# Layer-0 attention in steps of three quanta, a later turning in the tail, and another order of weight loads, in a two-layer kernel on eight cores

### Which function is being tuned?

```python
def reference(...):
    x = L0_attn_x                                  # 8 x 2048 x 1024, one batch row per core
    xn = _layernorm(x)
    s = _L0_attn_ref(xn, W1, b1, W2, b2, gamma, beta)
    g = _silu(_L0_ffn_ref(xn, ...))                # light ffn + heavy ffn on 1024 routed tokens
    x = x + s * g
    xn = _layernorm(x)
    s = _L1_attn_ref(xn, Wq, bq, Wk, bk, Wv, bv)   # int8 fake-quantised weights, softmax
    g = _silu(_L1_ffn_ref(xn, ...))                # five ternary matrices
    return x + s * g

def _L0_attn_ref(x, W1, b1, W2, b2, gamma, beta):  # 16 heads of 64
    u, v, q, k = jnp.split(jax.nn.silu(x @ W1 + b1), 4, axis=-1)
    ...
    scores = jnp.einsum('bqhd,bkhd->bhqk', qh, kh)
    attn = jax.nn.silu(scores) / S
    av = jnp.einsum('bhqk,bkhd->bqhd', attn, vh).reshape(B, S, D)
    return _layernorm(av * u, gamma, beta) @ W2 + b2

def _L1_ffn_ref(x, ...):                           # D_IN 1024, D_HID 4096
    h = silu(_tlin(x, w1_w, w1_s)) * _tlin(x, w2_w, w2_s)
    h = gelu(_tlin(h, h1_w, h1_s))
    h = gelu(_tlin(h, h2_w, h2_s))
    return _tlin(h, w3_w, w3_s)
```

### What does the change do?

In layer-0 attention the unit gives way to a step of three quanta: scores of two, contexts of all three quanta of the step before (where a block of 16 key tiles closes among them, only up to the closing one, and the rest at the end of the step), scores of the third, then projections, each now whole: eight matmuls, or for v a bias matmul of both halves first and then sixteen. `pt` has two buffers of three quanta in place of three of two. The side jobs are paced by the step. In the tail, the two turnings of the previous token tile come after the projection, gate and scale of the next one in place of around its projection. In layer 1 each weight load is put into its queue where the slot's last reader is issued, in one fixed order of all loads; the store of a kept weight tile stays at the tile's use.

```diff
-    pt = [big(f"pt{i}", 88 + 4 * i, [128, 2048], BF16) for i in range(3)]
+    pt = [big(f"pt{i}", 88 + 6 * i, [128, 3072], BF16) for i in range(2)]
...
-    bank_of = {}
-    def proj_uqk(p, nm, g, half):
+    def proj_uqk(p, nm, g):
-        if half == 0:
-            bank_of[0] = take()
-            wk("t", ld_wu[p])
-        b = bank_of[0]
-        for c in range(4 * half, 4 * half + 4):
+        b = take()
+        wk("t", ld_wu[p])
+        for c in range(NCH):
             (TN if c < NCH - 1 else TI)(lambda t, c=c, g=g, b=b, p=p, j=j: t.matmul(
                 pb(b), wuqk[p % 2][:, c, j * 128:(j + 1) * 128], xn[:, c, g * 512:(g + 1) * 512],
                 start=(c == 0), stop=(c == NCH - 1)))
-        if half == 0:
-            return
...
-    def proj_v2(p, tp, t2):
-        if t2 == 0:
-            bank_of[0] = take()
-            wk("t", ld_wv[p // 2], ld_b1v)
-        b = bank_of[0]
-        tt = 2 * tp + t2
-        for c in range(NCH):
-            TN(lambda t, c=c, tt=tt, t2=t2, b=b: t.matmul(
-                pb(b)[:, t2 * 256:(t2 + 1) * 256], xn[:, c, tt * 128:(tt + 1) * 128], wv2[:, c, :],
-                start=(c == 0), stop=False))
-        (TN if t2 == 0 else TI)(lambda t, t2=t2, b=b, p=p: t.matmul(
-            pb(b)[:, t2 * 256:(t2 + 1) * 256], ones_bf[0:1, :], b1v_bf[0:1, p * 128:p * 128 + 256],
-            start=False, stop=True))
-        if t2 == 0:
-            return
+    def proj_v2(p, tp):
+        b = take()
+        wk("t", ld_wv[p // 2], ld_b1v)
+        TN(lambda t, b=b, p=p: t.matmul(
+            pb(b).rearrange("p (t n) -> p t n", t=2), ones_bf[0:1, :],
+            b1v_bf[0:1, p * 128:p * 128 + 256].unsqueeze(1).to_broadcast([1, 2, 256]),
+            start=True, stop=False, skip_group_check=True))
+        for t2 in range(2):
+            tt = 2 * tp + t2
+            for c in range(NCH):
+                (TI if t2 == 1 and c == NCH - 1 else TN)(lambda t, c=c, tt=tt, t2=t2, b=b: t.matmul(
+                    pb(b)[:, t2 * 256:(t2 + 1) * 256], xn[:, c, tt * 128:(tt + 1) * 128], wv2[:, c, :],
+                    start=False, stop=(c == NCH - 1), skip_group_check=True))
...
-                        out.append((1, lambda tp=tp, h=h: proj_v2(n, tp, h)))
+                    out.append((1.2, lambda tp=tp: proj_v2(n, tp)))
...
-    pt_free = [None] * 3
+    pt_free = [None] * 2
     wk("s", *k_phaseA, *[tok(st) for st in qxr])
     av_free = [None]
-    pend = []
-    un = [0]
-
-    def av_unit(u):
-        ents, sl, ex = u
-        wk("t", ex)
-        for i, (p, g, tk) in enumerate(ents):
+    def context(quanta):
+        for (p, g, tk), sl, col, ex in quanta:
+            wk("t", ex)
             if tk == 0:
                 wk("t", av_free[0])
             for h in range(2):
-                (TI if h == 1 else TN)(lambda t, p=p, tk=tk, sl=sl, i=i, h=h: t.matmul(
+                (TI if h == 1 else TN)(lambda t, p=p, tk=tk, sl=sl, col=col, h=h: t.matmul(
                     psP[64 * h:64 * h + 64, 6, :],
                     v2[(p // 2) % 2][:, tk, (p % 2) * 128 + 64 * h:(p % 2) * 128 + 64 * h + 64],
-                    pt[sl][:, (2 * i + h) * 512:(2 * i + h + 1) * 512],
+                    pt[sl][:, col + h * 512:col + (h + 1) * 512],
                     start=(tk == 0), stop=(tk == NTT - 1), tile_position=(0, 64 * h), skip_group_check=True))
             if tk == NTT - 1:
                 wk("v", tok(ct), proj_done[(p, "u", g)])
...
                     au[:, p, 4 * g:4 * g + 4, 0:128], psP[:, 6, :].rearrange("p (t n) -> p t n", t=4), 1.0 / 2048.0,
                     u_p[p % 2][:, g * 512:(g + 1) * 512].rearrange("p (t n) -> p t n", t=4), OP.mult, OP.mult))
                 av_free[0] = au_done[p] = tok(cv)
-        pt_free[sl] = tok(ct)
-
-    def score_unit(which, ents):
+    def scores(step, which, ents):
         base = SETS[which]
-        sl = un[0] % 3
-        un[0] += 1
+        sl = step % 2
         wk("t", set_free[which])
         for i, (p, g, tk) in enumerate(ents):
             if g == 0 and tk == 0:
...
-        sc = tok(ct)
-        if len(pend) >= 2:
-            av_unit(pend.pop(0))
-        wk("s", sc, pt_free[sl])
+        wk("s", tok(ct), pt_free[sl])
...
-        SI(lambda s, sl=sl, n=n, base=base: s.activation(
-            pt[sl][:, 0:n * 1024], psP[:, base:base + 2 * n, :], AF.Silu))
+        o = 2048 * which
+        SI(lambda s, sl=sl, n=n, base=base, o=o: s.activation(
+            pt[sl][:, o:o + n * 1024], psP[:, base:base + 2 * n, :], AF.Silu))
         set_free[which] = tok(cs)
-        pend.append((ents, sl, tok(cs)))
+        return [(e, sl, o + i * 1024, tok(cs)) for i, e in enumerate(ents)]
 
     stream_ = [(p, g, tk) for p in range(8) for g in range(NTG) for tk in range(NTT)]
-    units = []
-    while stream_:
-        n = 2 - len(units) % 2
-        units.append((len(units) % 2, stream_[:n]))
-        stream_ = stream_[n:]
-
-    closes = [any(e[2] == NTT - 1 for e in ents) for _, ents in units]
-    UNIT = 1.72
+    steps = [(stream_[i:i + 2], stream_[i + 2:i + 3]) for i in range(0, len(stream_), 3)]
+    closes = [any(e[2] == NTT - 1 for e in a + b) for a, b in steps]
+    STEP = 3.6
...
-    cur = -1
-    fl = []
-    k = 0
-    for ui, (which, ents) in enumerate(units):
-        if ents[-1][0] > cur:
-            while k < len(fl):
-                fl[k][1]()
-                k += 1
-            cur += 1
-            fl = fills(cur)
-            tot = float(sum(w for w, _ in fl))
-            done = k = step = 0
-        score_unit(which, ents)
-        step += 1
-        while k < len(fl) and done <= tot * (step - 1) / 40.0:
-            done += fl[k][0]
-            fl[k][1]()
-            k += 1
-
-        backlog = max(0.0, backlog - UNIT)
+    def enter(ents):
+        if ents and ents[-1][0] > pair["cur"]:
+            while pair["k"] < len(pair["fl"]):
+                pair["fl"][pair["k"]][1]()
+                pair["k"] += 1
+            pair["cur"] += 1
+            pair["fl"] = fills(pair["cur"])
+            pair["tot"] = float(sum(w for w, _ in pair["fl"]))
+            pair["done"] = pair["k"] = pair["step"] = 0
+    pair = {"cur": -1, "fl": [], "k": 0}
+    due = []
+    for j, (ea, eb) in enumerate(steps + [([], [])]):
+        enter(ea)
+        new = scores(j, 0, ea) if ea else []
+        cut = len(due)
+        for i, q in enumerate(due):
+            if q[0][2] == NTT - 1:
+                cut = i + 1
+        context(due[:cut])
+        enter(eb)
+        if eb:
+            new += scores(j, 1, eb)
+        pair["step"] += 1
+        while (pair["k"] < len(pair["fl"])
+               and pair["done"] <= pair["tot"] * (pair["step"] - 1) / 20.0):
+            w, f = pair["fl"][pair["k"]]
+            pair["done"] += w
+            f()
+            pair["k"] += 1
+        context(due[cut:])
+        pt_free[(j + 1) % 2] = tok(ct)
+        due = new
+        backlog = max(0.0, backlog - STEP)
         room = 12.0
-        for d in range(7):
-            if 0 <= ui + d - 1 < len(closes) and closes[ui + d - 1]:
-                room = UNIT * (d + 1)
+        for d in range(4):
+            if j + d < len(closes) and closes[j + d]:
+                room = STEP * d + 1.0
                 break
         while job is not None:
             if job[1]:
                 idle += 1
-                if idle < job[1]:
+                if idle < (job[1] + 1) // 2:
                     break
                 idle = 0
-            elif len(job) > 2 and (not ring or backlog + job[0] > 1.6):
+            elif len(job) > 2 and backlog + job[0] > 1.7:
                 break
             elif backlog + job[0] > room + 0.6:
                 break
...
-        if ui % 7 == 4:
+                print("side jobs end at step", j, "of", len(steps))
+        if j % 7 in (2, 5):
             cast_next()
...
-    wslot_pos = [0]
-    wslot_done = [(None, None)] * NW
     wstreams = {q: [[stream(f"q{q}w{i}_{j}") for j in range(2)] for i in range(NW)] for q in "gy"}
-    def wslot(q):
-        i = wslot_pos[0] % NW
-        wslot_pos[0] += 1
-        wk(q, *wslot_done[i])
-        return i
...
-    def wide_queue(Qi, nm, j):
-        return "y" if Qi == 0 and nm == "h1" and j < NW else "g"
-    def load_wide(i, Qi, nm, j):
-        q = wide_queue(Qi, nm, j)
+    worder = []
+    for Qi in range(NQ2):
+        worder += [(Qi, "in", j) for j in range(16)]
+        for nm, k in (("h1", 32), ("h2", 32), ("w3", 8)):
+            worder += [(Qi, nm, j) for j in range(k)]
+    wpos = {w: n for n, w in enumerate(worder)}
+    wloads = {}
+    wqueued = [0]
+    def queue_load(free):
+        n = wqueued[0]
+        if n >= len(worder):
+            return
+        wqueued[0] += 1
+        Qi, nm, j = worder[n]
+        i = n % NW
+        q = "y" if n < 16 + NW else "g"
+        wk(q, *free)
+        ws = wstreams[q][i]
+        if nm == "in":
+            ld = []
+            for hh in range(2):
+                ht = 2 * j + hh
```

(110 more changed lines are left out.)

### Where does the old version spend its time?

One profiled execution on the slowest core, in us unless ns is written; L12 is line 12 of the kernel. 1 busy time (PEld: TensorE's weight loads), 2 busy tenths in 40 slices (PEclk: granted clock), 3 DMA queues, 4 the chain that ended last, 5 costly groups with the idle time before them and its releaser, 6 DMA issues.

```text
span 4334.8 us, 55332 instructions; the slowest of 8 cores (4320.8 to 4334.8 us)
## 1 busy us (share of the span) xinstructions
PE 3981.3 (92%) x20394; PEld 1682.6 (39%) x20394; DVE 1634.7 (38%) x1775; ACT 2096.9 (48%) x2027; POOL 417.3 (10%) x684
## 2 busy tenths in 40 slices
PE   6799578799676999999999999999999999999999
PEld 3233122244333543334444344444434444443444
DVE  6384411001444244433244353333444343255421
ACT  4788567730333055544245555443555554367201
POOL 4000110111110000000210000021000001100000
PEclk9899899999888999999999999999999999999999
DMA  5465755755333336999643333343333334433794
GB/s 155 73 98 101 100 105 98 121 88 119 130 119 113 109 129 156 219 213 207 192 143 121 111 129 124 114 156 134 113 128 128 119 123 138 138 121 118 219 309 145
DMA packets 146587, 593.20 MB, mean 137 GB/s; under 512 B 22517, under 2 KB 49429, under 8 KB 102677
## 3 DMA queue, kind: packets, MB, share of 16 engines
q0 software_dynamic: 80960, 448.84, 40.1%
q1 hardware_dynamic: 65370, 140.83, 10.1%
HBM read 637.80 MB, written 120.63 MB: 175 GB/s over the span
## 4 chain that ended last, share of the span: by engine, by line
PE 78%; DMA 7%; ACT 5%; DVE 4%; issue 3%; DVEq 2%; POOL 0%; SPq 0%; ACTq 0%; POOLq 0%
PE psP L1688 37%; PE psP L1655 9%; PE psP L1709 4%; PE psP L294 3%; PE psP L1482 3%; PE psP L1430 3%; PE psP L939 3%; PE psP L997 3%; PE psP L794 3%; PE psP L772 2%; PE psP L1308 2%; DVEq L153 2%; DMA wsl<-h2wt 2%; DMA w2s<-W 2%; ACT pt L803 2%
## 5 line engine op out<-in xcount | busy, mean ns | idle before, releaser
L1688 PE MATMUL psP<-hB,wsl 128*128 128x512 bf16 x4096 | 921.9, 381 | 27.2 <-DMA wsl<-h2wt 19.2
L1688 PE MATMUL psP<-hA,wsl 128*128 128x512 bf16 x4096 | 930.0, 381 | 14.2 <-DMA wsl<-h1b 10.5
L1506 DVE TENSOR_TENSOR accs<-accs,pt 128x2048 f32<-128x2048 f32 x192 | 440.1, 2292 | 901.9 <-ACT pt L1497 901.8
L1688 PEld LDWEIGHTS psP<-hB,wsl 128*128 128x128 bf16 x4096 | 394.1, 98 | 526.8 <-issue 78.4
L1688 PEld LDWEIGHTS psP<-hA,wsl 128*128 128x128 bf16 x4096 | 389.9, 98 | 521.0 <-issue 80.8
L1497 ACT ACTIVATE pt<-psP,nbias 128x1024 bf16<-128x1024 f32 x512 | 542.6, 1111 | 92.4 <-PE psP L1482 85.5
L803 ACT ACTIVATE pt<-psP 128x2048 bf16<-128x2048 f32 x341 | 483.4, 1454 | 131.2 <-PE psP L794 124.2
L1655 PE MATMUL psP<-xn,wsl 128*128 128x512 bf16 x2048 | 465.8, 388 | 1.2 <-DVE xn L1136 1.2
L1497 ACT ACT_TABLE_LOAD x200 | 256.6, 1283 | 363.6 <-PE psP L1482 334.3
L1695 ACT ACT_TABLE_LOAD x181 | 232.2, 1283 | 254.4 <-PE psP L1688 251.6
L1655 PEld LDWEIGHTS psP<-xn,wsl 128*128 128x128 bf16 x2048 | 203.0, 100 | 245.3 <-issue 15.7
(11 more groups left out here) (229 smaller groups left out, 3265.2 us busy)
## 6 DMA issues: line engine op xcount, KB each, us to landing
wsl<-h1b POOLq DMA_DIRECT2D x125, 1024.0 KB, 5.2
wsl<-h2b POOLq DMA_DIRECT2D x96, 1024.0 KB, 5.4
h1b<-h1wt POOLq DMA_DIRECT2D x32, 1024.0 KB
wsl<-h2wt POOLq DMA_DIRECT2D x32, 1024.0 KB, 13.9
h2b<-wsl SPq DMA_DIRECT2D x32, 1024.0 KB, 12.6
wsl<-w1b POOLq DMA_DIRECT2D x96, 256.0 KB, 3.4
wsl<-w2b POOLq DMA_DIRECT2D x96, 256.0 KB, 3.9
wsl<-w3b POOLq DMA_DIRECT2D x24, 1024.0 KB, 5.4
```

Source lines behind the costliest of these rows:

```text
L1506: VI(lambda v, a=a, sl=sl: v.tensor_tensor(accs[:], a[:], pt2[sl][:], OP.add))
L1688: emitter(lambda t, it=it, i=i, b=b, src=src: t.matmul(pb(b), wsl[i][:, it, :], src[:, it, :], start=(it == 0), stop=(it == 31)))
```

### How fast was the old version?

| what | before |
|---|---|
| median of three runs | 4344.51 us (4338.46 to 4861.43) |
| the profiled execution: its own time | 4336.69 us |
| its span on the slowest core | 4334.8 us |
| spans of the eight cores | 4320.8 to 4334.8 us, granted clock 0.969 to 0.972 |
| PE / ACT / DVE busy | 92% / 48% / 38% of the span |
| DMA | 593.20 MB, mean 137 GB/s |
| layer-0 attention: first to last score matmul | 127.7 to 825.8 us |

### What was predicted before the run?

TensorE was taken to pace layer-0 attention where projections fill it, with ScalarE as cap. Gains of 35 + 28 + 10 = 73 us, less some 10 for collisions, gave 4344.5 - 62 = 4282 us, range 4225 to 4335 us.

### What happened to the run time?

Faster: a run takes 3.0% less time than it did.

In ten runs each, the changed kernel took 0.970 of the time of the kernel before (95% interval 0.9679 to 0.9721), 4204.9 to 4219.6 us after and 4338.5 to 4344.5 us before. All comparisons use only runs in which the cores of neither die were clocked lower, as they were in other runs of both kernels. The forecast was 4282 us, 4225 to 4335.

The account below looks back on a forecast made before the run.

Parts of the forecast that it names:

- The tail's transposes of xn1b: Tail: transposes waited 69.5 us for ScalarE's normalisation; about half, the first four token tiles, stay untouched; 28 us counted as gain.
- The clock: Tail: the clock that the gaps before the transposes cost, included in the 28 us without a size of its own.
- Layer-0 attention: Layer-0 attention: fewer changes of matmul kind save 0.2 to 0.4 us a step, 34 to 60 over 171 steps; 35 counted.
- the cap: Layer-0 attention: ScalarE limits the gain, busy 33.2 us of 40 from 400 us on, about nine tenths of most of it.
- The stall behind the W2 loads: Layer-0 attention: TensorE's au eviction wait, 42.0 us once, lies behind VectorE's W2 sums awaiting loads; no gain counted.
- Weight loads: Wide weights: waits for h2wt, h1b and w3wt total about 40 us; earlier issue helps h2wt little; 10 us counted.
- The 10 us taken off for collisions: Whole kernel: some 10 us subtracted from the summed gain of 73 us for collisions that return.
- a gain of over 2%: Whole kernel: faster by over 2% needs the 42 us stall to shrink too; chance 0.24.
- The way to a slower kernel: Attention: one spare bank leaves ScalarE waiting 0.3 us a step, W2 stall grows 50 us; near 4385 us; slower 0.03.
- the forecast's price for a change of kind: Layer-0 attention: each change between kinds of matmul costs TensorE 0.10 us, from score matmul timings of 0.54 and 0.32 us.

### Why was the prediction wrong?

The kernel got 130 us faster, 3.0%, where 62 us and 1.4% were forecast. The main cause is one moved step of the tail: TensorE no longer waits twelve times for ScalarE's normalisation before it turns a token tile. That took the first stage of layer 1's feed-forward from 270.4 to 192.7 us, 56.5 us of it as waits and some 21 us as matmuls that no longer run at the lower clock. The direction of the forecast was right; its sum failed in one term, and its account of the attention's gain was right only in part.

- **The tail's transposes of xn1b, the normalised token tile: forecast 28 us, measured 78 in the whole change.** This is the failed step. It took the 69.5 us of waiting for ScalarE's normalisation and put "about half" on the first four token tiles, which the change doesn't touch. The waits by stage are 9.7 us for these four and 59.8 us for the other twelve, and 56.5 of the latter went. A window from 1240 us on holds 34.9 us of them, which is about half; but the stage in which the twelve tiles are turned begins at 1111.6 us. The clock was only named, not sized: TensorE stood still twelve times for 3.7 to 6.3 us, each time the next matmuls of 512 columns were slow (eight took 2.88 to 3.62 us in place of 1.89, four took 1.91 in place of 1.03), and the stage had a granted clock of 0.88. With 20 useless matmuls put into each gap the stage went from 270.4 to 248.7 us at a clock of 0.99, so the clock was worth about 21 us. With the turning of xn1b moved and nothing else, the stage fell to 195.2 us and the kernel to 0.981 of its time (0.9791 to 0.9830).
- **Layer-0 attention: forecast 35 us, measured 43.** The forecast counted changes between kinds of matmul (scores, contexts, projections) at 0.10 us each, 0.2 to 0.4 us a step of three quanta, and held that ScalarE caps the gain. (Its sum over 171 steps, 34 to 60 us, should have ended at 68.) A step with a v projection went from 4.15 to 3.80 us, inside that count. A block is 512 queries of one head pair and ends with VectorE's eviction into `au`. Of the 43 us, 26 came in the first sixteen blocks, 17 in the stretch with the W2 sums and none in the last seven blocks (110.8 us both times). The traces bear out the cap: from 160 to 480 us ScalarE was busy for 284.4 us before and 307.3 after, 0.89 and 0.96 of the time. But counting changes of kind isn't enough: with whole projections and nothing else changed such changes go, and yet the first sixteen blocks took 304.2 us against 301.1. So the even gain needs the rest of the attention change. Which part of that rest it is (scores and contexts of three quanta in one step, two larger buffers, the pacing by steps) was not tried one by one.
- **The stall behind the W2 loads: forecast none of it gained.** TensorE's wait for au evictions was 62.4 us before and 56.2 us after, and the longest fell from 42.0 to 23.3 us. One interval of 58.6 us between evictions gave way to two of 35.5 and 41.5 us, where undisturbed ones take 14 to 21. The stretch with these sums is 17 us shorter on the slowest cores. Whole projections with nothing else changed show 16, but over their cores kernels with the attention code of before took 246 to 267 us for this stretch, and the kernel with whole projections 240 to 247. By what way it got shorter is open.
- **Weight loads: forecast 10 us, measured 8.6 behind that first stage in the whole change.** With the new load order and nothing else changed the kernel took 0.9967 of its time (0.9947 to 0.9988), 16.8 us less behind the stage. The 10.5 us wait for the h1b weights went, and the wait for h2wt did not fall (19.2 us before, 22 to 24 after), as forecast for a stretch in which the DMA engines were nearly full (a share of 0.96). With the tail's order alone and the loads as before the same stretch was 10.1 us shorter on the slowest core, and over the eight cores it took 2929.7 to 2946.0 us, against 2930.5 to 2946.8 in the whole change. So there the new load order shows no gain on top, and why the two do not add up is open.
- **The 10 us taken off for collisions** cannot be told from nothing: tail, attention and loads changed one at a time sum to 3.3%, the whole is 3.0%, and each interval is about 0.2% wide on either side.
- **The range** of 4225 to 4335 us was built round a sum in which the tail's term was 28 us in place of 78; the measured time, 0.970 of 4344.5 or 4214 us, lies just below it. The forecast made a gain of over 2% depend on a shorter W2 stall, but the tail's 78 and the even attention's 26 us are 2.4% without it. The way to a slower kernel, with ScalarE starved of scores and a longer W2 stall, did not come: ScalarE was busier and that stretch shorter.

A smaller point: the forecast's price for a change of kind held. A change between full, row-tiled and column-tiled matmuls costs about 0.10 us beyond the matmuls themselves: four score matmuls hold the engine for 0.54 us until the next kind begins and two for 0.32. The Trainium skill ("TensorEngine Tiling (Array Packing)", section "Key Properties") says that changing the tiling mode drains TensorE; the 0.10 us agree with that.

### What carries over to other kernels?

Before a wait total is shared out among stages, cut it at the stage's first and last instruction, found from the instruction's own line; a round window can hide a large part of it, here 24.9 of 59.8 us. A wait of TensorE of several microseconds can be worth more than its length: look at the mean time of the same matmul form in that stage, which here was 414 ns against 379 for the same line in the later stages. Then see whether the consumer can be moved: transposes that wait for a chain of VectorE and ScalarE cost little (3 to 5 us of waiting in place of 59.8) once the next tile's independent matmuls stand before them. And before a difference between two stretches is put down to an edit, look at the same stretch on all eight cores and in kernels that leave it as it was.

### What did the runs show of the hardware?

Useless matmuls paid for themselves: 240 of them, 53.8 us of TensorE's time in waits that were there anyway, took 21.7 us off the stage by keeping the granted clock at 0.99 in place of 0.88. They are still the poorer cure, since the moved turning took off 75.2 us.

All eight cores ran dense matmuls at the 2.4 GHz level together: eight matmuls of 512 columns followed each other at about 0.215 us (1254.41 to 1256.13 us before), with granted clocks of 0.97 to 0.98 over the span.
